# Half of the placing transfers of each super issued from ScalarE's queue

**Profile.** One profiled execution on the slowest core, in us unless ns is written; L12 is line 12 of the kernel. 1 busy time (PEld: TensorE's weight loads), 2 busy tenths in 40 slices (PEclk: granted clock), 3 DMA queues, 4 the chain that ended last, 5 costly groups with the idle time before them and its releaser, 6 DMA issues. The chain is left out here.

```text
span 4020.9 us, 132047 instructions
## 1 busy us (share of the span) xinstructions
PE 2254.5 (56%) x48832; PEld 1923.5 (48%) x48832; DVE 3025.3 (75%) x6579; ACT 2101.2 (52%) x6563; POOL 2295.4 (57%) x2220
## 2 busy tenths in 40 slices
PE   4676600011466666666666666666666666666655
PEld 3444400011465555555556565555555555655544
DVE  7999999987666677676767776667766777677747
ACT  4998700001555556555556555556555556556532
POOL 0000010000777777777777777777777777777735
PEclk9888855555677788777877787778787788888777
DMA  3111100000788888888888888888888888873343
GB/s 112 51 54 50 58 18 0 0 0 27 208 225 227 225 227 226 223 226 225 227 222 224 227 225 225 226 225 227 225 225 224 224 226 228 225 202 62 57 85 98
DMA packets 372941, 652.50 MB, mean 162 GB/s; under 512 B 155209, under 2 KB 222763, under 8 KB 372364
## 3 DMA queue, kind: packets, MB, share of 16 engines
q0 software_dynamic: 167168, 445.03, 41.3%
q1 hardware_dynamic: 198508, 193.43, 17.5%
q10 hardware_dynamic: 6816, 6.95, 0.5%
HBM read 551.72 MB, written 62.43 MB: 153 GB/s over the span
## 5 line engine op out<-in xcount | busy, mean ns | idle before, releaser
L827 POOL DMA_INDIRECT kv<-kv_tab,slot_idx x1912 | 1970.3, 1030 | 586.5 <-issue 556.3
L920 PE MATMUL po<-ad,kv 128*32 128x128 f32 x30592 | 1295.4, 347 | 812.7 <-DMA ad<-at 810.1
L863 ACT ACTIVATE ex<-sx 32x128 f32<-32x128 f32 x3824 | 1174.9, 307 | 1013.4 <-DVE sx L1036 926.3
L920 PEld LDWEIGHTS po<-ad,kv 128*32 128x32 f32 x30592 | 1230.7, 144 | 914.5 <-issue 912.4
L975 DVE STREAM_TRANSPOSE kt<-kv 128x1024 f32<-128x1024 f32 x478 | 588.9, 1232 | 105.8 <-PE ps L904 70.2
L819 POOL DMA_INDIRECT qg<-q_tab,blk_src x239 | 243.8, 1020 | 550.2 <-DMA blk_src<-head_src 477.7
L904 PE MATMUL ps<-kt,qd 128*32 128x64 f32 x15296 | 431.6, 231 | 221.2 <-issue 153.4
L986 DVE STREAM_TRANSPOSE mt<-po 128x256 f32<-128x256 f32 x239 | 106.0, 443 | 571.1 <-PE po L920 537.9
L904 PEld LDWEIGHTS ps<-kt,qd 128*32 128x32 f32 x15296 | 330.2, 115 | 313.1 <-issue 293.8
L848 ACT ACTIVATE qd<-qt 32x256 f32<-32x256 f32 x956 | 395.7, 414 | 97.8 <-DVE qt L968 50.9
L1004 DVE TENSOR_REDUCE den<-ex 128x64 f32<-128x512 f32 x239 | 251.2, 1051 | 183.0 <-ACT ex L863 139.4
(11 more groups left out here) (176 smaller groups left out, 2417.0 us busy)
## 6 DMA issues: line engine op xcount, KB each, us to landing
ad<-at SPq DMA_DIRECT2D x1912, 64.0 KB
kv<-kv_tab,slot_idx POOLq DMA_INDIRECT x1912
sums<-summed SPq DMA_DIRECT2D x239, 128.0 KB
kv_tab<-qkv SPq DMA_DIRECT2D x49, 256.0 KB, 2.0
sums<-zero ACTq DMA_DIRECT2D x1, 6528.0 KB, 29.2
q_tab<-qkv SPq DMA_DIRECT2D x49, 128.0 KB, 1.7
qg<-q_tab,blk_src POOLq DMA_INDIRECT x239
firsts<-summed SPq DMA_DIRECT2D x239, 1.0 KB
```

What stands on the lines that cost most here:

```text
L827: gp.indirect_dma_start(out=kv[:, r, j, :], out_offset=None, in_=kv_tab, in_offset=bass.IndirectOffsetOnAxis(ap=slot_idx[:, k, j:j + 1].bi ...
L863: last = act.activation(ex[32 * q:32 * q + 32, k % 2, :, :, :].rearrange("p (f i) g h -> p i f g h", i=BT)[:, x], sx[32 * x:32 * x + 32, k ...
L920: last = pe.matmul(po[32 * x:32 * x + 32, k % 2, P * half:P * half + P], kv[:, k % RING, j, HD + g * DH:HD + (g + 1) * DH], ad[:, k % 2, : ...
```

**Starting point.**

- median of 3 runs: 4024.68 us (4021.16 to 4030.89)
- the profiled execution: time, span: 4022.74 us, 4020.9 us
- VectorE busy: 3025.3 us (75%)
- GpSimd busy: 2295.4 us (57%)
- TensorE matmuls busy: 2254.5 us (56%)
- ScalarE busy: 2101.2 us (52%)

**Computes.**

```python
# x: 6250 x 128; src, dst, kind: 200000 edges; heads: 8 of 32
Q = (x @ Wq.T + bq).reshape(-1, 8, 32)
K = (x @ Wk.T + bk).reshape(-1, 8, 32)
V = (x @ Wv.T + bv).reshape(-1, 8, 32)
scores = einsum('ehd,egd->ehg', Q[src], K[dst]) / sqrt(32)
attn = softmax(scores, axis=-1)
msg = einsum('ehg,egd->ehd', attn, V[dst]).reshape(-1, 256) + edge_emb[kind]
out = layernorm(x + segment_sum(msg @ Wo.T + bo, src, 6250))
```

**Change tried.** The sync queue issues the first four placing transfers of a super instead of all eight. ScalarE's program gets a function of its own that waits for the same two semaphores and issues the other four; it is called in step s for super s-1, after the copy of the sums and before the exponentials. Both count on the same semaphore.

```diff
@@ spread_out of the sync queue
-                    for n in range(BLK // 2):
+                    for n in range(BLK // 4):
                         r = slice(2 * SLOTS * n, 2 * SLOTS * (n + 1))
                         sp.dma_start(ad[r, k % 2, 2 * n:2 * n + 2, :],
                                      at[r, :, :, :, :].rearrange("p b j g h -> p b (j g h)")).then_inc(spread[k % RING], 16)
@@ ScalarE's program
+                def spread_out(s, k):
+                    act.wait_ge(weighed, s + 1)
+                    if late(s, 2):
+                        act.wait_ge(valued, 2 * s - 2)
+                    for n in range(BLK // 4, BLK // 2):
+                        r = slice(2 * SLOTS * n, 2 * SLOTS * (n + 1))
+                        act.dma_start(ad[r, k % 2, 2 * n:2 * n + 2, :],
+                                      at[r, :, :, :, :].rearrange("p b j g h -> p b (j g h)")).then_inc(spread[k % RING], 16)
+
@@ ScalarE's body(i, k)
                     if has(s - 3):
                         copy_sums(s - 3, (k - 3) % UNROLL)
+                    if has(s - 1):
+                        spread_out(s - 1, (k - 1) % UNROLL)
                     if has(s):
                         exps(i, k, s)
```

**Outcome.** The edit cost 9.0% of the run time.

The kernel went from 4024.58 us (4021.16 to 4030.89, 4 runs) to a median of 4385.94 us (4377.53 to 4395.77, 4 runs): ratio 1.0897, 95% interval 1.0867 to 1.0927, so 361 us slower. The profiled execution took 4377.53 us, its span is 4375.8 us.

What follows compares the result with a forecast made beforehand. GpSimd's gathers bound the kernel before (12.04 us a super); with the change the VectorE and ScalarE loop would, 11.4 + 2.1 = 13.5 us. (13.5 - 12.04) x 239 = +350 us, so 4024.7 + 350 = 4375 us, range 4270 to 4510.

Steps and rivals of the forecast that it cites:

- The pace before: Kernel before: GpSimd's nine gathers a super, 1.34 us each, 12.0 us, set the measured period of 12.04 us.
- The loop of den, subtraction, exponentials and den: VectorE and ScalarE in turn: 6.3 us to the subtraction's end, then exponentials, 11.4 us, 0.6 us under the period.
- Four issues: On ScalarE just ahead of the exponentials: 4 x 0.62 = 2.5 us, starting the exponentials 2.1 us later.
- The earlier placing: Sync queue with four issues fewer: last placing some 2.5 us sooner; even free placing brings at most some 30 to 40 us.
- two queues might slow each other: Sync queue and ScalarE issuing together: if they slow each other, the loss is more than 350 us; no separate chance given.
- The way to the faster side: ScalarE's issues cost next to nothing, exponentials start as before, earlier values remove GpSimd's few waits: 3990 us; faster had chance 0.06.

**Why the prediction was right.**

The forecast was 4375 us, and 4385.94 us was measured. The main cause is shown: four issues on ScalarE hold its sixteen exponentials back by 2.2 us in every super, on a loop through VectorE and ScalarE that has no room for them. An undisturbed round of the loop takes 11.3 us without them. With them the period is 13.54 us, where it was 12.04, so 1.5 us a super are lost, 239 times.

- The pace before was said to be GpSimd's, nine gathers at 1.34 us. Right as a floor: nine gathers back to back take 12.0 us, and the period stayed at 12.0 us when half of the placings were left out, and also when the changed kernel had half of its exponentials left out. But GpSimd was not alone. With one gather left out the kernel before fell only from 4018.88 to 3965.02 us, a period of 11.83 us, since a second path, read from the waits as that of the value products, ends just behind it; the forecast does not have that path. The changed kernel barely moved with one gather fewer (4385.94 to 4372.43), so there GpSimd only follows.
- The loop of den, subtraction, exponentials and den was read as 11.4 us from one super. Right: where nothing else interferes, the exponentials of the kernel before follow each other at 11.3 us, as in these lines of its timeline:

```profile
2423.07 5.09 ACT L863 ACTIVATE ex<-sx 32x128 f32<-32x128 f32 x16 [4.13 <-DVE sx L1036]
2434.35 5.09 ACT L863 ACTIVATE ex<-sx 32x128 f32<-32x128 f32 x16 [4.07 <-DVE sx L1036]
2445.63 5.10 ACT L863 ACTIVATE ex<-sx 32x128 f32<-32x128 f32 x16 [3.76 <-DVE sx L1036]
2457.36 5.08 ACT L863 ACTIVATE ex<-sx 32x128 f32<-32x128 f32 x16 [4.51 <-issue]
2473.74 5.09 ACT L863 ACTIVATE ex<-sx 32x128 f32<-32x128 f32 x16 [2.81 <-DVE sx L1036]
```

  The last step, 16.4 us, is a long one of a kind that the forecast does not have. Over 200 supers every tenth step had a mean of 15.4 us and the other nine 11.6; the program's loop is unrolled ten times, and what makes that step long was not tried. In the changed kernel the nine have a mean of 13.5 us and the tenth 13.7: the long step was absorbed. That the sum came out without it is partly luck; had the tenth step kept its 3.8 us on top, an estimate from these means is 3.8 x 23.9 = 90 us more.
- Four issues were said to cost ScalarE 2.5 us, at the sync queue's price, and to delay the exponentials by 2.1 us. They cost 2.4 to 2.5 us in most supers and up to 4.47, 2.65 in the mean; the added delay is 2.0 us in the usual super, as the first issue starts 0.2 us sooner than was assumed, and 2.22 - 0.04 = 2.18 us in the mean, as a few issues are long. Two small errors nearly cancel. ScalarE merely copying a scratch tile for as long, with all placings left on the sync queue, cost 321 of the 361 us.
- The earlier placing was said to be off the path that ends last, with at most 30 to 40 us to be had. The placing was 2.1 us sooner (forecast: some 2.5), and with four of eight placings left out and none on ScalarE the kernel took 4019.03 us, not to be told from the 4024.17 us of the kernel before beside it. The bound held, and there was less than that to gain.
- That two queues might slow each other was left as a way to a longer time. They do not: four issues on each took 2.44 and 2.58 us side by side in the usual super, the mean of all issues is no higher with two queues (0.64 us on each) than with one (0.66), and with half of the exponentials left out the changed kernel took 4015.22 us with both queues issuing. The 40 us between the scratch copies and the change agree with the longer issues (0.19 us a super in the delay).
- The way to the faster side, an issue that costs ScalarE next to nothing, is excluded: the exponentials start 2.0 us or more after the subtraction that they wait for, where it was 0.04.

The page "DMA: Bandwidth & Descriptors" of the Trainium skill, section "Issuing engines are not separate DMA queues", says that issuing from several engines saves only the issuing sequencer's time, "which is usually small relative to the DMA itself". The trace agrees that this time is what is saved on the sync queue (four issues fewer there, value products 2.1 us sooner). It is not small here: eight issues took 5.63 us in the mean, of 10 us from the weights to the value products. And the trace shows that the same 0.61 us an issue is then paid on ScalarE, where it was on the path that ends last.

**What to carry to other kernels.**

An issue is work of the engine whose queue it is in, and it stands in that engine's program order: price it there at its own duration (0.61 us here), and ask which instruction stands behind it and who waits for that one. Read the length of each loop between engines from one undisturbed round, not only the average period, and ask where the rounds that are longer come from. A delay costs about what it exceeds the slack of its loop by, which was 12.04 - 11.3 = 0.7 us here: 2.2 us cost 1.5. Near the limit it costs a little more: two issues, 0.8 us, cost 0.2.

**What the runs showed of the hardware.**

- Issues on the sync queue and on ScalarE's queue ran side by side at the full rate of each: medians of 0.592 and 0.611 us an issue, where the sync queue alone has 0.589, and means of 0.64 and 0.64, where it has 0.66.
- A few were much longer, up to 2.47 us for one on ScalarE's queue and 2.30 us on the sync queue. As a rule both queues were longer in the same super (the correlation of the two is 0.81 over 239 supers), as in this one of the kernel after:

```profile
2667.50 3.30 ACTq L863 DMA_DIRECT2D ad<-at  x4
2667.72 3.37 SPq L783 DMA_DIRECT2D ad<-at  x4
```

  The sync queue alone had single issues of up to 2.20 us in the kernel before, so it takes no second queue for that. What makes them long was not tried.
- The value products started 3.3 us sooner with half of the transfers left out, and 2.1 us sooner with all of them on two queues: issue time is a large part of the 10 us between the weights and the value products, but not all of it.
